# Three moves in an eight-layer kernel: a mask step behind the next pair minima, weight splits held back on GpSimd, router steps spread over attention

## The chip, the cores and the metric

The kernel runs on 1 core of one Trainium2 chip. The metric is the device time of one execution in microseconds (us). Engines are named as in the profile: PE (TensorE), ACT (ScalarE), DVE (VectorE), POOL (GpSimd, "Pool" in the text), SP (SyncE, which issues DMAs).

## The reference, cut to what matters

The network is four pairs of attention and feed-forward on x of 4 batches x 256 tokens x 128 features (1024 tokens, 8 tiles of 128), each pair with its own kind of attention and of experts.

```python
# layer 0 attention: 16 heads of 8, 256 queries, 64 context keys per batch, top 32 kept
scores = jnp.einsum('bhsd,bhnd->bhsn', Q, K) / SCALE
topk_scores, topk_indices = jax.lax.top_k(scores, 32)
sparse_weights = jax.nn.softmax(topk_scores, axis=-1)
...
# layer 2 attention: 16 heads of 64, 256 + 64 keys, of which the 64 are masked
weight = jax.nn.softmax(jnp.where(mask, q @ k.T, neg)); out = weight @ v @ Wout
# layer 2 feed-forward: 8 experts, top 2 of a softmax router; w = probs * mask / sum
h1 = gelu(nx @ up_W + up_b); experts 0,4 / 1,5 / 2,6 pass extra "special" layers
```

## The kernel before, in words

Each engine has one program written by hand as a sequence of calls (`pe_program`, `act_program`, `dve_program`, `pool_program`); what an engine does next is fixed by the order of the code, and engines wait for each other on semaphores.

**Layer 0 attention** (`Attention0`) goes through 8 tiles i = 0..7, two to a batch b. For tile i DVE forms minima of pairs of scores (`dve_pairs`, L627 and L628; it waits for the scores and the negated scores that ACT copies, L591 and L593), the row maximum (L639, L641), then for 32 short lists eight largest (L643), their removal (L646), the next eight (L650), and from these the threshold of each head (L653, L656). Pool compares the tile's scores with the threshold, group by group of 8 heads (L696, L700: `pool_compare`). PE transposes the comparisons and the exponentials (L540, L549) and counts ranks (L556, L557), and DVE masks the transposed exponentials with the count: that is `dve_probsT(i, g)`, L662, one step for each of two groups g = 0, 1 ("the two mask steps"). The two mask steps of tile i-1 stand in tile i's lists on DVE. When both tiles of a batch are masked, PE multiplies with the spread values (`pe_pv`, L567), after which Pool may spread the values of the next batch (`pool_values`, L685) and only then compares the next even tile, because its program has them in that order. PE makes the scores of tile i+1 (L523) behind the counts of group 0 of tile i-1. DVE ends the stage with four comparisons of tile 7 (L710), a split (L270) and the router (L758 and on).

**Layer 2 attention** (`Attention12`, which also serves layer 1) has 4 batches of 8 head pairs j. For each pair DVE adds the mask and takes the negated maxima (L1619, L1622), ACT takes exponentials (L1573), DVE copies a part of the transposed probabilities (L1628) and normalises the next pair (L1636, L1639), PE does scores, transposes and the product with the values (L1500, L1516, L1517, L1530). Between batches PE makes keys and queries (L1448, L1465) and DVE copies the keys out of PSUM (L1601). In the middle of batch 2 the normalisation that the next feed-forward needs is done for the first half of the tokens: statistics (L189, L192) at pair 0, r = (var)^-1/2 on Pool (L201 to L210), xhat on DVE (L217) at pair 1. In batch 3, behind pair 0, DVE runs the router of the first half (`Router.dve`, L760 to L803, a chain of small dependent steps, each waiting with `stepped()` for the one before) and `Split.dve` (L270).

**Pool's weight splits** (`pool_expert`, L1885 and L1887; `pool_spec`, L1896 and L1898) divide the float32 weights of feed-forward 2 into a rounded part and a rest. The first three (expert 0, special "0", expert 1: six instructions) stand right behind the attention's last input copy (L1431, L1432) in Pool's program, whenever that is.

Of the kernel before, what the change touches and what calls it, by code (L numbers as in the profile page):

```python
# [18 lines left out]
B, S, N, D = 4, 256, 64, 128  # L19
# [439 lines left out]
class Attention0:  # L459
# [171 lines left out]
    def dve_lists(self, dve, i):  # L631

        k, v, tt, s_top = self.k, self.k.nc.vector, i % TB, self.s_top
        base = self.PER * i
        wait(dve, s_top, base)
        self.dve_pairs(dve, i)
        wait(dve, self.s_e, i - 1)
        dve.wait_ge(self.s_lst, 2 * i + 2)
        v.tensor_reduce(k.nm[:, tt, :], k.lst[:, H0:self.LISTS, :], AX, ALU.min).then_inc(s_top, 1)  # L639
        dve.wait_ge(s_top, base + 1)  # L640
        v.tensor_scalar(k.nb[:, tt, :], k.nm[:, tt, :], self.scale, None, ALU.mult).then_inc(s_top, 1)  # L641
        for n in range(self.LISTS):
            v.max(k.top[:, n, 0:8], k.lst[:, n, :]).then_inc(s_top, 1)  # L643
        dve.wait_ge(s_top, base + self.TOP8)
        for n in range(self.LISTS):
            v.match_replace(k.w[:, n, :], k.top[:, n, 0:8], k.lst[:, n, :], imm_value=NEG).then_inc(s_top, 1)  # L646
        yield
        dve.wait_ge(s_top, base + self.CUT)
        for n in range(self.LISTS):
            v.max(k.top[:, n, 8:16], k.w[:, n, :]).then_inc(s_top, 1)  # L650
        yield
        dve.wait_ge(s_top, base + self.TOP16)
        v.scalar_tensor_tensor(k.least[:, :, :], k.top[:, H0:self.LISTS, :], -1.0, k.top[:, 0:H0, :], ALU.mult, ALU.max).then_inc(s_top, 1)  # L653
        dve.wait_ge(s_top, base + self.LEAST)
        wait(dve, self.s_cmp, 4 * (i - 1))
        v.tensor_reduce(k.thr[:, tt, :], k.least[:, :, :], AX, ALU.min).then_inc(s_top, 1)  # L656
# [57 lines left out]
class Router:  # L714
# [24 lines left out]

    def dve(self, dve, layer, half, bank=7):  # L740

        k, v = self.k, self.k.nc.vector
        n = 2 * layer + half
        ts = slice(HALF * half, HALF * half + HALF)
# [16 lines left out]
        dve.wait_ge(self.s_read, n + 1)  # L761
        for t in range(HALF):
            step(v.max(mx[:, t, :], lg[:, t, :]))
        stepped()
        if layer != 1:
            v.tensor_tensor(pr, lg, mx[:, :, 0:1].to_broadcast([P, HALF, E]), ALU.subtract).then_inc(self.s_sub, 1)
# [1 line left out]
            dve.sem_inc(self.s_sub, 1)  # L768
        for t in range(HALF):
            step(v.max_index(ix[:, t, :], mx[:, t, :], lg[:, t, :]))  # L770
        stepped()
        step(v.tensor_copy(ixf, ix[:, :, 0:2]))
        stepped()
        iota = const(k, "iota8").unsqueeze(1).to_broadcast([P, HALF, E])
        hit = lambda out, c: v.tensor_tensor(out, iota, ixf[:, :, c:c + 1].to_broadcast([P, HALF, E]), ALU.is_equal)
# [2 lines left out]
            return  # L778
        step(hit(comb, 0))
        if layer == 3:  # L780
            stepped()
            none = comb[:, :, E - 1:E]
            step(v.tensor_scalar(oh[:, :, 0:1], none, -2.0, 2.0, ALU.mult, ALU.add))
            step(v.tensor_tensor(comb[:, :, 0:1], comb[:, :, 0:1], none, ALU.add))
            stepped()
            v.memset(none, 0.0).then_inc(self.s_c, 1)
            return
        step(hit(oh, 1))
        stepped()
        step(v.tensor_tensor(comb, comb, oh, ALU.add))  # L790
        stepped()
        self.exps += 1
        dve.wait_ge(self.s_e, self.exps)
        if layer == 0:
            step(v.tensor_reduce(sm, pr, AX, ALU.add))
        step(v.tensor_tensor(comb, comb, pr, ALU.mult))
        stepped()
        if layer == 2:
            step(v.tensor_reduce(sm, comb, AX, ALU.add))
            stepped()  # L800
        step(v.reciprocal(sm, sm))
        stepped()
        v.tensor_tensor(comb, comb, sm.unsqueeze(2).to_broadcast([P, HALF, E]), ALU.mult).then_inc(self.s_c, 1)  # L803

# [589 lines left out]
class Attention12:  # L1394
# [125 lines left out]
    def pe_pv(self, pe, b, j):  # L1520
# [5 lines left out]
        for c in range(3):  # L1526
            r = P if c < 2 else N
            for hh in range(2):
                h = 2 * j + hh
                mm = k.nc.tensor.matmul(k.ps[64 * hh:64 * hh + 64, 7, 0:S], k.av[0:r, c, h * 64:(h + 1) * 64],  # L1530
                                        k.apt[0:r, j % 2, hh, c, :], start=(c == 0), stop=(c == 2))
        mm.then_inc(self.s_pv, 1)

    def oT_read(self, e, b, j):

# [1012 lines left out]
def act_attention12(k, act, a, own, following, layer):  # L2548
# [6 lines left out]
    for b in range(B):  # L2555
        for j in range(a.NP):
# [4 lines left out]
            a.act_probsT(act, b, j)  # L2561
            if j:
                a.act_oT(act, b, j - 1)
            if b == B - 1 and j == 0 and layer != 1:
                split.act(act, layer, following)
                rt.act(act, layer, 0)
        a.act_oT(act, b, a.NP - 1)
        if b + 1 < B:
            a.act_exps(act, b + 1, 0)
# [8 lines left out]
def dve_program(k, dve):  # L2578
# [9 lines left out]
    for i in range(a0.TILES):  # L2588
        b, second = i // TB, i % TB == 1
        lists = a0.dve_lists(dve, i)  # L2590
        next(lists)
        if i == 0:
            cx.dve_norm(dve)
            cx.dve_v0(dve)
            cx.dve_mask(dve)
        elif second and b:
            a0.dve_ctx(dve, b - 1)
        if i:
            a0.dve_probsT(dve, i - 1, 0)
        next(lists)  # L2600
        if i:
            a0.dve_probsT(dve, i - 1, 1)
        if i == a0.TILES - 2:
            norm.dve_stats(dve, N_F0, a0.ready)
        elif i == a0.TILES - 1:
# [4 lines left out]
            cx.dve_k3(dve)  # L2610
    last = a0.TILES - 1
    a0.dve_compare_last(dve)
    split.dve(dve, 0, N_F0)
    rt.dve(dve, 0, 0, 2)
    a0.dve_probsT(dve, last, 0)
# [136 lines left out]
def dve_attention12(k, dve, a, before, own, following, layer, routed):  # L2752
# [8 lines left out]
    for b in range(B):  # L2761
        for j in range(a.NP):
# [20 lines left out]
                norm.dve_xh(dve, following)  # L2783
            elif (b, j) == (3, 0) and routed:
                routed.dve_dispatch(dve, 0, PVB)
            elif (b, j) == (3, 0):
                rt.dve(dve, layer, 0, PVB)
                split.dve(dve, layer, following)
        if b + 1 < B:
            a.dve_maxes(dve, b + 1, 0)  # L2790
        a.dve_x(dve, b)
# [4 lines left out]
def pool_program(k, pool):  # L2796
# [46 lines left out]
    norm.pool(pool, N_A2)  # L2843
    pool_attention12(k, pool, a2, N_A2 + 1, N_F2, f1)

    f2.pool_expert(pool, 0)
    f2.pool_spec(pool, 0, "0")
    f2.pool_expert(pool, 1)
# [284 lines left out]
```

## Time and profile before

| what | value |
|---|---|
| median of 3 runs | 1133.93 us (1132.63 to 1135.32) |
| profiled execution, its own time | 1134.9 us |
| its span in the trace | 1133.1 us |
| PE busy | 960.8 us (85%) |
| DVE busy | 675.6 us (60%) |
| ACT busy | 486.2 us (43%) |
| POOL busy | 239.0 us (21%) |
| chain that ended last | PE 60%, DVE 20%, issue 6%, ACT 5%, POOL 5%, DMA 4% |
| granted clock of PE, mean | 0.92 |

Busy shares are averages over stages with different limits: in layer 0 attention (about 20 to 180 us of the span) PE waits and DVE works almost without a gap; layer 2 attention lies at about 560 to 718 us. Times in rows are us from the start of the span.

### The profile page before, as it was taken

How to read it: one execution, taken by the hardware profiler on the slowest of the kernel's cores; microseconds unless marked ns; L12 is line 12 of the kernel's file. 1: busy time of each engine (PE TensorE's matmuls, PEld its weight loads, DVE VectorE, ACT ScalarE, POOL GpSimd, SP SyncE). 2: the span in 40 equal slices, each digit the busy share in tenths (PEclk: the TensorE clock that was granted, in tenths of full speed). 3: DMA queues.
4: the chain of work that ended last, by engine and by line, in shares of the span. 5: the costliest groups of instructions: out<-in, count | busy, mean ns of one | idle time of the engine just before them, and what ended most of it. 6: DMA issues, size and time to landing. Idle time of an engine off the chain costs nothing.

```text
span 1133.1 us, 16996 instructions
## 1 busy us (share of the span) xinstructions
PE 960.8 (85%) x5887; PEld 719.0 (63%) x5894; DVE 675.6 (60%) x2619; ACT 486.2 (43%) x1179; POOL 239.0 (21%) x245
## 2 busy tenths in 40 slices
PE   3536558999999979889998798889898999987998
PEld 2323226999665558845564465678787788864896
DVE  3989896321666652277576849577814568146434
ACT  2454444534455535556664646423423043232321
POOL 4444561232000011210003100422133010111211
PEclk9676667999999989999999899989999899976999
DMA  7000000222000037640000000001012000000793
GB/s 275 19 1 1 1 1 12 83 75 103 1 1 1 1 129 225 227 165 1 1 1 1 1 1 1 1 1 56 1 57 75 1 20 8 13 29 13 252 331 112
DMA packets 30339, 64.99 MB, mean 57 GB/s; under 512 B 2728, under 2 KB 18992, under 8 KB 29360
## 3 DMA queue, kind: packets, MB, share of 16 engines
q1 hardware_dynamic: 28208, 59.69, 15.5%
q0 software_dynamic: 1024, 2.10, 0.6%
q10 hardware_dynamic: 1024, 2.14, 0.5%
q8 instruction: 47, 0.77, 0.3%
q14 instruction: 36, 0.29, 0.1%
HBM read 58.15 MB, written 5.77 MB: 56 GB/s over the span
## 4 chain that ended last, share of the span: by engine, by line
PE 60%; DVE 20%; issue 6%; ACT 5%; POOL 5%; DMA 4%; SPq 0%; POOLq 0%; DVEq 0%; ACTq 0%
PE ps L875 16%; PE ps L935 5%; PE ps L1530 5%; PE ps L1992 4%; PE ps L1500 3%; PE ps L1516 3%; DVE a_negmax L1622 3%; PE ps L1485 3%; PE ps L1448 2%; PE ps L1546 2%; PE ps L1190 2%; PE ps L1465 2%; PE ps L1349 2%; DVE a_probs L1639 2%; PE ps L523 2%
## 5 line engine op out<-in xcount | busy, mean ns | idle before, releaser
L1573 ACT ACTIVATE a_probs<-ps,a_negmax 128x320 f32<-128x320 f32 x192 | 99.3, 524 | 89.1 <-DVE a_negmax L1622 89.1
L1622 DVE TENSOR_REDUCE a_negmax<-ps 128x2 f32<-128x640 f32 x96 | 77.7, 822 | 26.9 <-PE ps L1500 19.8
L1500 PE MATMUL ps<-a_k,a_q 64*128 64x320 f32 x384 | 71.7, 481 | 22.6 <-ACT a_probs L1573 22.6
L1530 PE MATMUL ps<-a_probsT,a_v 128*64 128x256 f32 (+1 forms) x576 | 80.8, 398 | 4.9 <-ACT a_oT L1589 4.6
L2004 ACT ACTIVATE f_h<-ps,vecs_sb 128x512 f32<-128x512 f32 x64 | 44.1, 689 | 91.2 <-PE ps L875 91.0
L1516 PE MATMUL ps<-consts_sb,a_probs 128*128 128x128 f32 x384 | 71.0, 287 | 4.5 <-DVE a_probs L1639 2.1
L1639 DVE TENSOR_SCALAR a_probs<-a_probs,a_sums 128x320 f32<-128x320 f32 x192 | 66.9, 391 | 3.4
L1500 PEld LDWEIGHTS ps<-a_k,a_q 64*128 64x128 f32 x384 | 32.7, 191 | 55.3 <-ACT a_probs L1573 42.2
L201 POOL TENSOR_SCALAR r<-mv 128x4 f32<-128x4 f32 x16 | 3.2, 202 | 295.1 <-DVE mv L192 294.8
L1516 PEld LDWEIGHTS ps<-consts_sb,a_probs 128*128 128x128 f32 x384 | 47.7, 146 | 26.9 <-ACT a_probsT L1581 20.8
L2109 DVE SCALAR_TENSOR_TENSOR x_res<-ps,r_comb,x_res 128x128 f32<-128x128 f32 x64 | 18.0, 344 | 74.3 <-PE ps L1992 74.3
L1581 ACT ACTIVATE a_probsT<-ps 128x512 f32<-128x512 f32 x96 | 52.1, 601 | 21.4 <-PE ps L1517 21.4
L1530 PEld LDWEIGHTS ps<-a_probsT,a_v 128*64 128x64 f32 (+1 forms) x576 | 33.8, 136 | 41.9 <-issue 35.2
L935 PEld LDWEIGHTS ps<-wf_sb,f_h 128*128 128x128 f32 x512 | 59.5, 192 | 1.3
L935 PE MATMUL ps<-wf_sb,f_h 128*128 128x128 f32 x512 | 59.9, 275 | 0.0
L958 DVE SCALAR_TENSOR_TENSOR x_res<-ps,r_comb,x_res 128x128 f32<-128x128 f32 x64 | 18.0, 344 | 69.4 <-PE ps L935 65.2
L1992 PE MATMUL ps<-wf_sb,f_h 128*128 128x128 f32 x512 | 58.5, 275 | 0.0
L1992 PEld LDWEIGHTS ps<-wf_sb,f_h 128*128 128x128 f32 x512 | 58.0, 192 | 0.3
L945 ACT ACTIVATE f_h<-ps 128x512 f32<-128x512 f32 x64 | 37.2, 599 | 41.4 <-PE ps L875 37.9
L1517 PE MATMUL ps<-consts_sb,a_probs 128*64 128x128 f32 x192 | 53.8, 280 | 0.0
L875 PE MATMUL ps<-f_xT_low,f_w_high_r 128*128 128x512 f32 x128 | 52.7, 411 | 0.4 <-DVE a_probT L662 0.4
L875 PE MATMUL ps<-xhat_r,f_w_high_r 128*128 128x512 f32 x128 | 50.9, 398 | 0.0
(302 smaller groups left out, 2332.5 us busy)
## 6 DMA issues: line engine op xcount, KB each, us to landing
wf_sb<-wf_dram SPq DMA_DIRECT2D x24, 512.0 KB, 3.4
ws_sb<-wf_dram SPq DMA_DIRECT2D x16, 768.0 KB, 5.4
ws_sb<-wf_dram SPq DMA_DIRECT2D x22, 514.0 KB, 5.0
ws_sb<-ws_dram SPq DMA_DIRECT2D x4, 1024.0 KB, 6.3
wa_sb<-wf_dram SPq DMA_DIRECT2D x5, 768.0 KB, 6.4
routed_y<-wf_sb SPq DMA_DIRECT2D x8, 256.0 KB, 5.6
ws_sb<-ws_dram SPq DMA_DIRECT2D x4, 512.0 KB, 5.7
routed_x<-f_w_high SPq DMA_DIRECT2D x2, 704.0 KB, 11.8
```

The costliest lines, as they stand in the source:

```text
L875: mm = nc.tensor.matmul(out, w, x, start=(n == 0), stop=(n == len(passes) - 1))
L935: mm = k.nc.tensor.matmul(k.ps[:, 4 + u % 2, t * P:(t + 1) * P], k.h[:, u % 2, f, t * P:(t + 1) * P], w[:, F + f * P:F + (f + 1) * P], sta ...
L1500: k.nc.tensor.matmul(k.ps[:, m, 0:self.KEYS], k.aq[64 * hh:64 * hh + 64, j, qt * P:(qt + 1) * P], k.ak[64 * hh:64 * hh + 64, j, :], start= ...
L1516: k.nc.tensor.transpose(k.ps[:, 4 + hh, c * S + qt * P:c * S + (qt + 1) * P], prob[:, c * P:(c + 1) * P], const(k, "ident"))
L1517: mm = k.nc.tensor.transpose(k.ps[0:N, 6, hh * S + qt * P:hh * S + (qt + 1) * P], prob[:, S:self.KEYS], const(k, "ident"))
L1530: mm = k.nc.tensor.matmul(k.ps[64 * hh:64 * hh + 64, 7, 0:S], k.av[0:r, c, h * 64:(h + 1) * 64], k.apt[0:r, j % 2, hh, c, :], start=(c == ...
L1573: k.nc.scalar.activation(k.ap[:, slot, :], k.ps[:, m, 0:self.KEYS], ACT.Exp, bias=k.anm[:, slot:slot + 1], scale=1.0, accum_out=k.asm[:, s ...
L1581: k.nc.scalar.activation(k.apt[:, j % 2, hh, 0:2, :], k.ps[:, 4 + hh, :].rearrange("p (c q) -> p c q", c=2), ACT.Copy).then_inc(self.s_ta, 1)
L1622: v.tensor_reduce(k.anm[:, slot:slot + 2], k.ps[:, banks, 0:self.KEYS], AX, ALU.max, negate=True).then_inc(self.s_mx, 2)
L1639: v.tensor_scalar(k.ap[:, m, :], k.ap[:, m, :], k.asm[:, m:m + 1], None, ALU.mult).then_inc(self.s_pn, 1)
L1992: mm = k.nc.tensor.matmul(k.ps[:, 4 + d % 2, tt * P:(tt + 1) * P], h[:, half, f, tt * P:(tt + 1) * P], k.wf[:, e % 2, F + f * P:F + (f + 1 ...
L2004: m = a(k.h[:, half, f, :], src, ACT.Gelu, bias=v("up_b", 4 * FC, e * FC + f), scale=1.0)
```

## The change

Three edits, none of which adds or removes arithmetic.

1. Layer 0 attention: the second mask step of tile i-2 now stands in tile i, behind its pair minima and maximum (L641) and ahead of its lists; before, it stood in tile i-1 behind the second search of the lists. The normalisation of tile 7's slot (xhat) now comes ahead of the second search.
2. Pool waits, ahead of its first split for feed-forward 2, until PE has made the first keys of layer 2 attention's last batch (`keys_begun`).
3. In layer 2's last batch the router's steps on DVE are a generator, and one or two of them stand behind each head pair; the split follows at pair 1; ACT's exponential of the router moves from pair 0 to pair 3. Other layers run the same generator at once.

```diff
@@ dve_lists (Attention0)
         v.tensor_scalar(k.nb[:, tt, :], k.nm[:, tt, :], self.scale, None, ALU.mult).then_inc(s_top, 1)
+        yield
         for n in range(self.LISTS):
             v.max(k.top[:, n, 0:8], k.lst[:, n, :]).then_inc(s_top, 1)
...
             v.max(k.top[:, n, 8:16], k.w[:, n, :]).then_inc(s_top, 1)
-        yield
@@ Router
+    def dve_steps(self, dve, layer, half, bank=7):
...
             step(v.max(mx[:, t, :], lg[:, t, :]))
+        yield
         stepped()
...
+    def keys_begun(self, e, b):
+        e.wait_ge(self.s_k, self.K0 + self.NK * b + 1)
@@ act_attention12
-            if b == B - 1 and j == 0 and layer != 1:
-                split.act(act, layer, following)
-                rt.act(act, layer, 0)
+            if b == B - 1 and layer != 1:
+                if j == 0:
+                    split.act(act, layer, following)
+                elif j == 3:
+                    rt.act(act, layer, 0)
@@ dve_program
         next(lists)
+        if i > 1:
+            a0.dve_probsT(dve, i - 2, 1)
+        next(lists)
...
             a0.dve_probsT(dve, i - 1, 0)
-        next(lists)
-        if i:
-            a0.dve_probsT(dve, i - 1, 1)
...
     a0.dve_compare_last(dve)
+    a0.dve_probsT(dve, last - 1, 1)
@@ dve_attention12
-            elif (b, j) == (3, 0):
-                rt.dve(dve, layer, 0, PVB)
-                split.dve(dve, layer, following)
+            elif b == 3 and layer == 2:
+                if j == 0:
+                    steps = rt.dve_steps(dve, layer, 0, PVB)
+                elif j == 1:
+                    split.dve(dve, layer, following)
+                next(steps, None)
+                if j > 3:
+                    next(steps, None)
@@ pool_program
     pool_attention12(k, pool, a2, N_A2 + 1, N_F2, f1)
+    a2.keys_begun(pool, B - 1)
     f2.pool_expert(pool, 0)
```

The order of DVE's instructions in tile 2 of layer 0 attention, as a difference (lines of the second search and the lists shift by one in the changed file, so L643 and L644, L646 and L647, L650 and L651 are the same statements):

```order
 L641 TENSOR_SCALAR a_nb<-a_negmax 128x16
-L643 MAX a_top<-a_lists 128x8 x32
-L646 MATCH_REPLACE a_w<-a_top,a_lists 128x32 x32
-L662 SCALAR_TENSOR_TENSOR a_probT<-ps,a_probT 128x4x128
-L650 MAX a_top<-a_w 128x8 x32
-L662 SCALAR_TENSOR_TENSOR a_probT<-ps,a_probT 128x4x128
+L662 SCALAR_TENSOR_TENSOR a_probT<-ps,a_probT 128x4x128
+L644 MAX a_top<-a_lists 128x8 x32
+L647 MATCH_REPLACE a_w<-a_top,a_lists 128x32 x32
+L662 SCALAR_TENSOR_TENSOR a_probT<-ps,a_probT 128x4x128
+L651 MAX a_top<-a_w 128x8 x32
 L653 SCALAR_TENSOR_TENSOR a_least<-a_top 128x256
```

Two mask steps remain in the tile; the second one (group 1) moved from just ahead of L653 to just behind L641, and belongs to the tile before the last instead of the last.

Pool's program at the end of layer 2 attention's inputs, before:

```order
L1431 COPY a_in<-xT 128x256 [waits a12_v,a12_k,norm_xT]
L1432 COPY a_in<-c2T 128x64
L1885 CAST f_w_high_r<-wf_sb 128x512 [waits f2_w0]
L1887 TENSOR_TENSOR wf_sb_r<-wf_sb,f_w_high_r 128x512 [waits f2_split_high]
L1896 CAST f_ws_high<-ws_sb 128x2048 [waits f2_spec_0_loaded]
```

and now:

```order
L1447 COPY a_in<-xT 128x256 [waits a12_v,a12_k,norm_xT]
L1448 COPY a_in<-c2T 128x64
L1905 CAST f_w_high_r<-wf_sb 128x512 [waits f2_w0,a12_k]
L1907 TENSOR_TENSOR wf_sb_r<-wf_sb,f_w_high_r 128x512 [waits f2_split_high]
L1916 CAST f_ws_high<-ws_sb 128x2048 [waits f2_spec_0_loaded]
```

No instruction moved in Pool's own order; the first split waits for one semaphore more (a12_k, the keys).

DVE's program in layer 2's last batch from the end of pair 0 on, before (the router and the split in one piece):

```order
L760 COPY r_lg<-ps 128x32
L763 MAX r_mx<-r_lg 128x8 x4
L766 TENSOR_TENSOR r_pr<-r_lg,r_mx 128x32
L770 MAX_INDEX r_ix<-r_mx,r_lg 128x8 x4
...
L803 TENSOR_TENSOR r_comb<-r_comb,r_sm 128x32
L270 TENSOR_TENSOR f_xT_low<-xT,xhat_r 128x512
L1619 TENSOR_TENSOR ps<-ps,maskf 128x2x64
```

and now:

```order
L766 COPY r_lg<-ps 128x32
L769 MAX r_mx<-r_lg 128x8 x4
L1639 TENSOR_TENSOR ps<-ps,maskf 128x2x64
L1642 TENSOR_REDUCE a_negmax<-ps 128x2
...
L270 TENSOR_TENSOR f_xT_low<-xT,xhat_r 128x512
L773 TENSOR_TENSOR r_pr<-r_lg,r_mx 128x32
L777 MAX_INDEX r_ix<-r_mx,r_lg 128x8 x4
L1639 TENSOR_TENSOR ps<-ps,maskf 128x2x64
```

Two groups of router instructions now stand behind pair 0, the next two with the split behind pair 1, and the remaining eight behind pairs 2 to 6.

## Rows read from the trace of the kernel before

**Rows 1.** The page, busy us, share and instructions of each engine

```profile
PE 960.8 (85%) x5887; PEld 719.0 (63%) x5894; DVE 675.6 (60%) x2619; ACT 486.2 (43%) x1179; POOL 239.0 (21%) x245
```

**Rows 2.** Stretches of tiles 3, 5, 7: us, busy PE, PEld, DVE, ACT, POOL, clock

```profile
77.55:96.57 19.02, 9.56 (x65) 5.69 (x58) 18.74 (x139) 9.45 (x26) 10.28 (x7) 0.81 0.00 1
113.44:135.11 21.67, 12.53 (x65) 6.76 (x58) 17.47 (x138) 9.11 (x26) 10.30 (x7) 0.61 0.00 1
153.01:174.81 21.80, 10.20 (x59) 6.62 (x52) 21.52 (x142) 7.68 (x23) 18.00 (x17) 0.58 0.00 0
```

**Rows 3.** Idle of DVE ahead of L662, 55 to 152 us: releaser, us, times

```profile
  PE ps L557: 9.9, 5
```

**Rows 4.** Timeline: start, us, engine, line, operands, [idle before <-releaser]; two mask steps

```profile
59.58 0.69 DVE L662 SCALAR_TENSOR_TENSOR a_probT<-ps,a_probT 128x512 f32<-128x512 f32 x1 [2.61 <-PE ps L557]
...
133.60 0.69 DVE L662 SCALAR_TENSOR_TENSOR a_probT<-ps,a_probT 128x512 f32<-128x512 f32 x1 [3.93 <-PE ps L557]
```

**Rows 5.** Timeline of tile 5, which starts at 113.44

```profile
112.67 1.44 PE L567 MATMUL ps<-a_probT,a_vbd 128*32 128x256 f32 x16 [0.78 <-DVE a_probT L662]
...
115.64 0.46 DVE L643 MAX8 a_top<-a_lists 128x8 f32<-128x32 f32 x4
...
115.90 2.35 POOL L685 TENSOR_TENSOR a_vbd<-v,consts_sb 128x1024 f32<-128x1024 f32 x1 [10.35 <-PE ps L567]
...
124.54 0.63 PE L557 MATMUL ps<-a_gtT,a_count 128*128 128x512 bf16 x1 [0.30 <-issue]
...
131.33 0.59 ACT L593 ACTIVATE a_neg_sc<-ps 128x512 f32<-128x512 f32 x1
```

**Rows 6.** Timeline of tile 3, which starts at 77.55

```profile
78.84 2.34 POOL L685 TENSOR_TENSOR a_vbd<-v,consts_sb 128x1024 f32<-128x1024 f32 x1 [9.45 <-PE ps L567]
...
92.45 0.59 ACT L593 ACTIVATE a_neg_sc<-ps 128x512 f32<-128x512 f32 x1
```

**Rows 7.** Timeline of tile 7, which starts at 153.01

```profile
158.44 1.04 POOL L696 TENSOR_TENSOR a_over<-a_sc,a_threshold 128x512 f32<-128x512 f32 x1
...
167.38 0.68 DVE L662 SCALAR_TENSOR_TENSOR a_probT<-ps,a_probT 128x512 f32<-128x512 f32 x1
...
171.54 2.45 DVE L217 TENSOR_SCALAR xhat<-x_res,mv,r 128x128 f32<-128x128 f32 x4
```

**Rows 8.** Stretches of pairs in layer 2 attention's batch 2, columns as in rows 2

```profile
613.04:627.00 13.96, 7.14 (x50) 3.49 (x47) 13.68 (x18) 3.45 (x11) 13.28 (x12) 0.94 0.00 1
631.43:637.53 6.10, 6.10 (x34) 3.80 (x32) 4.34 (x13) 3.89 (x13) 0.00 (x0) 0.67 0.01 3
637.53:641.97 4.44, 4.44 (x36) 2.63 (x32) 4.16 (x11) 3.12 (x11) 0.00 (x0) 1.00 0.01 2
```

**Rows 9.** Timeline of the same place: DVE's xhat, Pool's first and last split

```profile
618.70 8.38 DVE L217 TENSOR_SCALAR xhat<-x_res,mv,r 128x128 f32<-128x128 f32 x4
...
616.51 0.72 POOL L1885 CAST f_w_high_r<-wf_sb 128x512 fp32r<-128x512 f32 x1
...
625.73 1.26 POOL L1887 TENSOR_TENSOR wf_sb_r<-wf_sb,f_w_high_r 128x512 fp32r<-128x512 f32 x1
```

**Rows 10.** Timeline: the same xhat step in feed-forward 0, Pool idle

```profile
196.04 1.12 DVE L217 TENSOR_SCALAR xhat<-x_res,mv,r 128x128 f32<-128x128 f32 x4 [1.44 <-POOL r L204]
```

**Rows 11.** Timeline in feed-forward 2: DVE reads PSUM while Pool splits

```profile
731.04 1.04 POOL L1896 CAST f_ws_high<-ws_sb 128x1024 fp32r<-128x1024 f32 x1
...
731.33 0.69 DVE L2053 TENSOR_TENSOR f_z<-ps,rows_sb 128x512 f32<-128x512 f32 x1 [3.79 <-PE ps L875]
```

**Rows 12.** Timeline of DVE as batch 3's keys begin

```profile
650.25 0.68 DVE L1639 TENSOR_SCALAR a_probs<-a_probs,a_sums 128x320 f32<-128x320 f32 x2
```

**Rows 13.** Timeline of DVE in the router, batch 3

```profile
681.86 0.19 DVE L775 TENSOR_TENSOR r_comb<-consts_sb,r_ixf 128x32 f32<-128x32 f32 x1
681.96 0.18 DVE L775 TENSOR_TENSOR r_oh<-consts_sb,r_ixf 128x32 f32<-128x32 f32 x1
682.18 0.19 DVE L790 TENSOR_TENSOR r_comb<-r_comb,r_oh 128x32 f32<-128x32 f32 x1
```

More of the change, by code:

```diff
@@ L740, in dve @@
     def dve(self, dve, layer, half, bank=7):
+        for _ in self.dve_steps(dve, layer, half, bank):
+            pass
+    def dve_steps(self, dve, layer, half, bank=7):
         k, v = self.k, self.k.nc.vector
@@ L770, in dve @@
             step(v.max_index(ix[:, t, :], mx[:, t, :], lg[:, t, :]))
+        yield
         stepped()
         step(v.tensor_copy(ixf, ix[:, :, 0:2]))
+        yield
         stepped()
@@ L780, in dve @@
         if layer == 3:
+            yield
             stepped()
@@ L784, in dve @@
             step(v.tensor_tensor(comb[:, :, 0:1], comb[:, :, 0:1], none, ALU.add))
+            yield
             stepped()
@@ L788, in dve @@
         step(hit(oh, 1))
+        yield
         stepped()
         step(v.tensor_tensor(comb, comb, oh, ALU.add))
+        yield
         stepped()
@@ L796, in dve @@
         step(v.tensor_tensor(comb, comb, pr, ALU.mult))
+        yield
         stepped()
@@ L799, in dve @@
             step(v.tensor_reduce(sm, comb, AX, ALU.add))
+            yield
             stepped()
         step(v.reciprocal(sm, sm))
+        yield
         stepped()
```

## The prediction, on record before the changed kernel ran

> **What bounds the kernel now.** I read the page first: PE is busy 85% of the span and DVE 60% [rows 1], so an average says "PE". Then I cut the span into stages. The edits touch two of them, and both are DVE's. In layer 0 attention I cut at the start of each tile's pair minima; tiles 3, 5 and 7 take 19.02, 21.67 and 21.80 us with DVE busy 18.74, 17.47 and 21.52, and PE at most 12.53 [rows 2]. What is not busy is seen in the waits ahead of the mask step L662: 9.9 us in five waits, all for PE's rank count L557 [rows 3], and every one ahead of a second mask step. The longest are 2.61 in tile 1 and 3.93 in tile 5 [rows 4]; the other three lie in the even tiles 2, 4 and 6 and make 9.9 - 2.6 - 3.9 = 3.4. In layer 2 attention an undisturbed pair takes 4.44 us with DVE busy 4.16, and one pair of batch 2 takes 13.96, DVE busy all but 0.28 of it [rows 8]. The reader is to see there that busy is not the same as working: the xhat step, 1.12 us when Pool is idle [rows 10], lasts 8.38, and it ends when Pool's last split does, 625.73 + 1.26 = 626.99 [rows 9].
>
> **Pool's splits held back.** The disturbed pair should take 4.44 and about 1.1 for xhat (the statistics of the same norm lie ahead of the stretch). It took 13.96 [rows 8, 10], so 13.96 - 5.5 = 8.4 us come back: 7.3 on xhat and the rest on the normalisations L1639 just ahead. PE stood meanwhile, and its granted clock is 0.67 in a later pair, which takes 6.10 instead of 4.44 [rows 8]: another 1.7 us, which go when PE isn't left standing. Together 10.1. Nothing else holds that pair: PE is busy 7.14 of 13.96.
>
> The splits take 626.99 - 616.51 = 10.5 us of Pool [rows 9] and now begin with the first keys of batch 3. That is at about the time of the last L1639 row of batch 2 (650.25 to 650.93) [rows 12], since DVE's first key copy follows it. One or two instructions of the kind that was held may still meet the first, short split: 0 to 1.3 us (its two instructions last 0.72 and, by the like row, 1.26 [rows 9]). I take 0.5, since only half the row lies beside the split. Behind it DVE copies keys out of PSUM for some 8 us, then waits, takes maxima out of PSUM and copies out of PSUM. The nearest row of such an instruction beside a split is L2053, which reads PSUM, starts 0.3 into a Pool cast and takes its usual 0.69 [rows 11]. So I price them at nothing; the bound above is the first rival. The splits end 50 us ahead of feed-forward 2. Queued behind Pool's wait are only the splits and the norm of the last half, which needs batch 3's output anyway.
>
> No row here shows a plain copy out of PSUM beside a long split. On this the Trainium skill, GPSIMD Engine Reference, Key points, says that GpSimd shares its SBUF interfaces with VectorE, with contention for instructions in a 2-port mode or with two SBUF inputs, which a copy out of PSUM is not. By it these copies cost nothing.
>
> **The router spread.** DVE does the same small steps. In one piece each waits for the one before, and starts come 0.22 apart (681.96 to 682.18); two that don't depend come 0.10 apart (681.86 to 681.96) [rows 13]. Of the chain's waits some five to seven are now met by a pair's work in between, at 0.12 each: 0.6 to 0.8. One stall of about 3.5 us of router and split in one pair also becomes several of 0.2 to 1, which leaves PE's clock alone; the like loss after xhat was 1.7 [rows 8], here the hole is 0.4 as long, so I take 0.5 (0 to 0.7 is the bound). Sum 1.1 (0.6 to 1.5). The Trainium skill, VectorE: DVE Perf Modes, The DRAIN you can't avoid, says that a semaphore between two DVE instructions costs nothing extra. By that rule the first 0.7 is nothing, and the sum would be 0.5; the row speaks for the 0.12. ACT's exponential at pair 3 stands ahead of what DVE needs it for at pair 4, so it delays nobody.
>
> **The mask step moved.** In tile 1 the wait of 2.61 and the step itself, 0.69 [rows 4], go: -3.3, since the negated scores, DVE's next wait, come ahead of that count in PE's and ACT's order. In tiles 2, 4, 6 one second mask step leaves and one comes, and the waits go: -3.4. The count that was late now has a tile's start to arrive.
>
> In odd tiles something is late next. The product L567 needs the moved step, which now stands 2.2 us into the tile (tile 5: L643 at 115.64, start 113.44 [rows 2, 5]) instead of ahead of it. What follows is a chain: mask step 2.2 + 0.7; L567 to Pool's start 115.90 - 112.67 = 3.2 [rows 5] (1.6 at twice the clock); spreading of values 2.3 [rows 5, 6]; so Pool compares the even tile from 8.5 us into the tile on (6.8 at best), where it began at 118.2 - 113.4 = 4.8. From there to the end of the negated scores that the next pair minima need were 131.92 - 118.2 = 13.7 us in tile 5 and 93.04 - 81.2 = 11.9 in tile 3 [rows 5, 6]: 20.4 to 22.2 after the start, 18.7 at best. DVE's own work is 21.67 - 3.93 = 17.7 in tile 5, so it waits ahead of L627 instead of L662. I take 21.2 for tile 3 (was 19.02: +2.2; bounds -0.3 to +3.2) and 21.6 for tile 5, which was at the slow end already (was 21.67: -0.1; bounds -3.0 to +0.5).
>
> In tile 7 Pool's compare began at 158.44, and the first mask step ran at 167.38 = start + 14.4 [rows 7]. Its count comes 125.17 - 118.2 = 7.0 after the compare starts [rows 5]. The compare moves from start + 5.4 by 3.7 (tile 5) or more, to about 10; the count is there at 17, so the mask step comes 2.6 later. xhat, 2.45 beside Pool's casts [rows 7], meets more of them, as it comes while Pool still has six splits ahead: +0.8. One mask step is outside the tile now but ahead of the split and router. Together +3.4 (1.5 to 4.5) at the stage's end.
>
> Sum: -3.3 - 3.4 + 2.2 - 0.1 + 3.4 = -1.2 (with all bounds one way -8.5, the other +1.5). It is most of the waits given back.
>
> **Total.** -1.2 - 10.1 + 0.5 - 1.1 = -11.9. The profiled execution had 1134.9, 1.0 above the median of the runs; taken from the median 1133.93 it gives **1122.0**. Nothing between the stages hangs on absolute time: weights for feed-forward 2 were in SBUF when Pool split them at 616, so a shift passes on.
>
> **The rivals.**
> - *Layer 0 gains in full.* L567 runs at the fast clock and Pool's chain is short: -8.5 there instead of -1.2, 1114.7. For it: tile 3's granted clock is 0.81. Against: 0.61 and 0.58 in the others [rows 2], and PE idles for 3 us ahead of L567 now.
> - *Key copies are held too.* If Pool's splits hold copies out of PSUM, the six splits hold six copies to 10.5 us and two more come at 1.4, instead of some 7.6 for all eight, and PE's clock falls: +3 to +7 us, so 1125 to 1129. Against it: L2053 [rows 11].
> - *The hold wasn't worth its length.* PE or ACT would have made DVE wait in that pair anyway, and only half of the 10.1 comes back: 1127. Against: PE busy 7.14 of 13.96 [rows 8].
> - *Slower.* The chain mask step, L567, values, compare, scores makes each odd tile so long that it eats all else. The rest gains 3.3 + 3.4 + 9.6 + 1.1 = 17.4; slower by 0.2% (2.3 us) needs 19.7, or 6.6 in each odd tile, where my worst are 3.2, 0.5 and 4.5. It would give 1136 and more; it decides if L567 starts 4 us later than I say.
>
> **How the numbers follow.** As summed 0.68; layer 0 in full 0.14; key copies held 0.08; hold worth half 0.07; slower 0.03. The range 1116 to 1128 takes in the bounds of the likeliest, half of the second and nearly all of the third and fourth. 0.2% is about what a measurement of this kernel tells from no change. Faster by more: 0.68 + 0.14 + 0.08 + 0.04 = 0.94; within: the rest of the fourth, 0.03; slower 0.03.
>
> **What would show it.** Right: xhat of batch 2 at about 1.1 us and no pair of batch 2 above 6; Pool's six splits beside the key copies, these at 0.5; batch 3's pairs at 4.5 to 5.3 each; in layer 0 no wait ahead of the second mask step, but waits of 3 to 4 us ahead of L627 after tiles 3 and 5, and Pool's compare some 8.5 into odd tiles. Wrong: key copies longer than 0.5 beside splits, tile 3 under 19.5, or a router chain as long in sum as before.

## The result, and the profile after

The changed kernel takes 1126.24 us (median of 8 runs, 1122.19 to 1129.97) against 1133.95 of the kernel before (8 runs, 1131.07 to 1138.96), a ratio of 0.9926 with a 95% interval of 0.9901 to 0.9951: 8.4 us faster, 5.6 to 11.2. On record was 1122.0 in a range of 1116 to 1128. The profiled execution had 1125.29, with a span of 1123.4.

The page of the changed kernel, busy us, share and instructions of each engine, and its chain that ended last:

```profile
PE 958.3 (85%) x5894; PEld 716.4 (64%) x5894; DVE 663.9 (59%) x2619; ACT 485.6 (43%) x1179; POOL 240.0 (21%) x245
...
PE 60%; DVE 22%; issue 5%; POOL 5%; ACT 4%; DMA 3%; SPq 0%; DVEq 0%; POOLq 0%; ACTq 0%
```

Against [rows 1] it is DVE's busy time that moved, 675.6 to 663.9, with the same 2619 instructions: those that had been held count as busy. PE's went from 960.8 to 958.3 and Pool's from 239.0 to 240.0. To see where, I cut both traces at seven places and read the differences, after less before: up to tile 0's pair minima +2.4, from there to the last reciprocal of the sums (L669) +2.2, to batch 2's statistics in layer 2 attention -0.6, to batch 3's first key copy -9.8, to the last half's statistics -1.6, feed-forward 2 -0.5, the rest -1.7. Sum -9.6 of a span that is 9.7 shorter. The first of these is no effect of the change: DVE waits for the second load of x, 5.67 us instead of 3.02.

```profile
14.02 0.87 DVE L189 BATCH_NORM_STATS2 stat<-x_res 128x6 f32<-128x128 f32 x4 [5.67 <-DMA x_res<-x_dram]
```

**Layer 2 attention.** Windows of the changed kernel's batch 2, the pair with xhat and an undisturbed one (columns as in [rows 2]), and then its timeline: xhat, and the end of the batch with Pool's first splits.

```profile
617.05:622.50 5.45, 4.71 (x34) 2.51 (x32) 5.17 (x18) 3.45 (x11) 3.09 (x6) 1.00 0.00 2
626.93:631.37 4.44, 4.33 (x32) 2.63 (x32) 4.16 (x12) 3.45 (x13) 0.00 (x0) 1.00 0.00 0
```

```profile
621.47 1.11 DVE L217 TENSOR_SCALAR xhat<-x_res,mv,r 128x128 f32<-128x128 f32 x4
...
644.09 1.04 DVE L1659 TENSOR_SCALAR a_probs<-a_probs,a_sums 128x320 f32<-128x320 f32 x2
644.28 0.67 POOL L1905 CAST f_w_high_r<-wf_sb 128x512 fp32r<-128x512 f32 x1 [23.72 <-PE ps L1464]
...
648.23 4.54 POOL L1918 TENSOR_TENSOR ws_sb_r<-ws_sb,f_ws_high 128x2048 fp32r<-128x2048 f32 x1
648.45 0.49 DVE L1621 COPY a_k<-ps 128x320 f32<-128x320 f32 x1 [0.91 <-PE ps L1464]
```

The pair that took 13.96 [rows 8] takes 5.45, its xhat 1.11 instead of 8.38 [rows 9], and the next pairs 4.43 to 4.44 at a clock of 1.00. At the new place two normalisations meet the first split and take 1.04 instead of 0.68 [rows 12]. Behind them a key copy takes 0.49 in the middle of a 4.54 us subtraction, and waits for PE, not for Pool.

**Layer 0 attention.** Windows of tiles 3, 5 and 7, of the comparisons (L710 to L270) and from there to L669; then DVE's waits from 55 to 176 us.

```profile
76.03:98.83 22.80, 12.16 (x64) 6.03 (x64) 17.56 (x138) 7.70 (x23) 12.34 (x9) 0.55 0.00 1
115.29:135.98 20.69, 9.87 (x64) 5.27 (x64) 17.57 (x139) 7.70 (x23) 10.53 (x8) 0.75 0.00 0
152.67:176.12 23.45, 11.17 (x67) 6.52 (x68) 19.10 (x143) 7.29 (x22) 16.27 (x15) 0.63 0.00 1
176.12:180.75 4.63, 3.94 (x21) 3.32 (x22) 4.63 (x6) 1.61 (x3) 2.89 (x2) 0.50 0.00 0
180.75:192.81 12.06, 10.20 (x69) 6.60 (x68) 4.59 (x27) 7.03 (x13) 0.00 (x0) 0.78 0.01 2
```

```profile
DVE a_probT L662 <- PE ps L557: 9.3, 3, 4.0
DVE a_lists L627 <- ACT a_neg_sc L593: 2.6, 2, 2.2
```

DVE waits 9.3 + 2.6 = 11.9 us, where it waited 9.9 [rows 3]. The second mask step no longer waits; three first ones do, those of the odd tiles. How tile 3 comes to 22.80 is in its timeline, which starts at 76.03:

```profile
78.22 0.69 DVE L662 SCALAR_TENSOR_TENSOR a_probT<-ps,a_probT 128x512 f32<-128x512 f32 x1
...
78.97 1.94 PE L567 MATMUL ps<-a_probT,a_vbd 128*32 128x256 f32 x16 [3.38 <-DVE a_probT L662]
...
82.72 2.34 POOL L685 TENSOR_TENSOR a_vbd<-v,consts_sb 128x1024 f32<-128x1024 f32 x1 [14.16 <-PE ps L567]
85.02 1.04 POOL L696 TENSOR_TENSOR a_over<-a_sc,a_threshold 128x512 f32<-128x512 f32 x1
...
92.02 0.69 DVE L662 SCALAR_TENSOR_TENSOR a_probT<-ps,a_probT 128x512 f32<-128x512 f32 x1 [2.74 <-PE ps L557]
...
98.14 0.59 ACT L593 ACTIVATE a_neg_sc<-ps 128x512 f32<-128x512 f32 x1
98.83 0.69 DVE L627 TENSOR_TENSOR a_lists<-ps,a_sc 128x512 f32<-128x512 f32 x1 [2.23 <-ACT a_neg_sc L593]
```

PE idles 3.38 us for the moved step; Pool's compare begins 9.0 us into the tile; negated scores end 13.7 behind it. The same compare began at 81.2 - 77.6 = 3.6 us into the tile before [rows 2, 6].

At the stage's end something stands that the prediction did not have. Four comparisons that took 2.42 from the first to the split take 4.03 and the moved step 0.6, since two of them now lie beside Pool's last split for feed-forward 0 and its addition:

```profile
176.18 1.76 POOL L928 TENSOR_TENSOR wf_sb_r<-wf_sb,f_w_high_r 128x512 fp32r<-128x512 f32 x1
176.73 1.76 DVE L710 TENSOR_TENSOR a_gt<-a_sc,a_threshold 128x512 bf16<-128x512 f32 x1
177.90 1.17 POOL L678 TENSOR_TENSOR x_res<-x_res,a_y 128x256 f32<-128x256 f32 x1
178.41 1.21 DVE L710 TENSOR_TENSOR a_ge<-a_sc,a_threshold 128x512 bf16<-128x512 f32 x1
```

### The profile page after: what moved, and what is told of

The parts are those of the page before. It is cut to its first block, busy times and chain, and to the rows that moved or that the text cites. A ratio compares the mean times of both kernels' runs of the same rounds, so it can differ in the third digit from the quotient of the medians.

```text
span 1123.4 us, 17004 instructions
## 1 busy us (share of the span) xinstructions
PE 958.3 (85%) x5894; PEld 716.4 (64%) x5894; DVE 663.9 (59%) x2619; ACT 485.6 (43%) x1179; POOL 240.0 (21%) x245
## 4 chain that ended last, share of the span: by engine, by line
PE 60%; DVE 22%; issue 5%; POOL 5%; ACT 4%; DMA 3%; SPq 0%; DVEq 0%; POOLq 0%; ACTq 0%
PE ps L891 15%; PE ps L951 5%; PE ps L1546 5%; PE ps L2012 5%; PE ps L1365 3%; DVE a_negmax L1642 3%; PE ps L1206 3%; PE ps L1516 3%; PE ps L1501 3%; PE ps L1532 3%; PE ps L1464 2%; PE ps L1566 2%; DVE a_probs L1659 2%; PE ps L1481 2%; ACT a_probs L1593 1%
## 5 line engine op out<-in xcount | busy, mean ns | idle before, releaser
L1532 PE MATMUL ps<-consts_sb,a_probs 128*128 128x128 f32 x384 | 68.2, 280 | 5.8 <-ACT a_probsT L1601 2.8
```

The source lines that it names most:

```text
L1532: k.nc.tensor.transpose(k.ps[:, 4 + hh, c * S + qt * P:c * S + (qt + 1) * P], prob[:, c * P:(c + 1) * P], const(k, "ident"))
```

## The experiments

Two theories stand against each other. **Mine after the traces:** the hold gives all, the router a little, and the mask step costs 2 to 3 us, because the product L567 became late. **The rival, my sum on record:** the mask step gives 1.2, and its +2.2 in the trace is one execution's chance, as the x load is. "Stage" below is the stretch from tile 0's pair minima to L669, which holds neither the x load nor any later stage.

**One edit of the three at a time.** The kernel before with only edit 2 (e1_hold), only edit 1 (e2_mask), only edit 3 (e3_router), and with edits 2 and 3 (e4_hold_router). Their diffs are the parts of the change above:

```diff
@@ e1_hold
+    a2.keys_begun(pool, B - 1)
     f2.pool_expert(pool, 0)
@@ e2_mask
         next(lists)
+        if i > 1:
+            a0.dve_probsT(dve, i - 2, 1)
+        next(lists)
...
-        next(lists)
-        if i:
-            a0.dve_probsT(dve, i - 1, 1)
```

> The kernel before with one edit of the three: Pool's first splits wait for the last batch's first keys. Theory (GpSimd's splits held xhat and its neighbours, and nothing else bounded that pair): -9.8 us, as the stretch from batch 2's pair 1 to batch 3's first key copy read in the two traces, so a ratio near 0.991 and some 1124. Rival (part of the change's gain came from the router spread or from layer 0): -6 or less. In the trace xhat of batch 2 at 1.1, key copies at 0.49, layer 0 as before (from tile 0's first pair minima to the last reciprocal of the sums 163.3).

> The kernel before with one edit of the three: the second mask step behind the next tile's maximum. Theory from the two traces (the waits come back as longer odd tiles, and the stage's end meets Pool's splits): the stretch from tile 0's first pair minima to the last reciprocal of the sums goes from 163.3 to about 165.5, so +2 and 1136. Rival, my sum on record: -1.2, so 1133, and the stretch 162.1. The time alone hardly tells 3 us apart; the stretch does.

> The kernel before with one edit of the three: the router's steps spread over batch 3's pairs. Theory: -1.1 to -1.2, the time within the measurement of before; the stretch from batch 3's first mask addition to the end of the last normalisation shorter by 1.2. Rival (a semaphore between two DVE steps costs nothing): -0.5.

> The changed kernel without the moved mask step (the other two edits). Theory: -9.8 and -1.2 without layer 0's +2, so 11 us under before, 1123, and 2 to 3 us under the changed kernel. Rival, my sum on record: the moved mask is worth -1.2, so this one is 1 us over the changed kernel.

| kernel | median, us | ratio to before (1135.48), interval | stage |
|---|---|---|---|
| e1_hold | 1125.66 | 0.9915 (0.9888 to 0.9942) | 163.23 |
| e2_mask | 1138.28 | 1.0022 (1.0005 to 1.0040) | 166.19 |
| e3_router | 1133.75 | 0.9995 (0.9973 to 1.0017) | 163.21 |
| e4_hold_router | 1123.80 | 0.9897 (0.9865 to 0.9928) | 160.01 |

The hold alone is worth 0.0085 x 1135.5 = 9.7 us (6.6 to 12.7). The mask step alone makes the kernel slower, by 2.5 us (0.6 to 4.5), and its stage is 2.9 longer. The rival falls. The router alone can't be told from nothing by time. Without the mask step, e4_hold_router is 3 us under the changed kernel by ratio, as the theory had it, but the two intervals overlap, and its profiled execution was lucky: its stage took 160.0, the others' 163.2. The order there is the same; tiles 5 and 7 took 20.1 and 20.3, where the kernel before has 21.7 and 21.8, and the granted clock in tile 5 was 0.75 instead of 0.61.

Windows of the whole stage, before and with the mask step alone, and of the kernel e5_even that follows:

```profile
24.90:188.22 163.32, 90.48 (x452) 53.70 (x460) 145.07 (x1145) 77.41 (x214) 76.71 (x63) 0.67 0.03 12
```

```profile
24.80:190.99 166.19, 89.83 (x452) 51.64 (x460) 143.97 (x1145) 77.08 (x214) 77.78 (x63) 0.66 0.04 13
```

```profile
23.36:179.56 156.20, 90.17 (x459) 52.60 (x460) 143.98 (x1145) 77.15 (x214) 76.97 (x63) 0.68 0.06 19
```

All engines do the same work in nearly the same busy time in 156, 163 and 166 us: the stage is set by the order of waits, and within the old order it still varied from 160.0 to 163.3.

**Is it the late product?** In e5_even the mask step moves for even tiles only. An odd tile's second step keeps its old place in the next, even tile, and so the product is not late.

```diff
-        if i > 1:
+        if i > 1 and not second:
             a0.dve_probsT(dve, i - 2, 1)
...
             a0.dve_probsT(dve, i - 1, 0)
+        next(lists)
+        if i and not second:
+            a0.dve_probsT(dve, i - 1, 1)
```

The two mask-step calls belong to tiles i-2 and i-1, and the second one stands ahead of the thresholds L653 again.

> The changed kernel, with the second mask step moved for even tiles only: odd tiles' second mask step stands again ahead of the thresholds of the next (even) tile, so that the product with the spread values starts as early as in the kernel before. Theory (what the moved step gives back is the late product, Pool's late values and compare, and the scores behind them in PE's order): tile 1 keeps its 3 us, tile 5 loses its wait of 3.9 down to what the scores allow, about 3, tiles 2, 4 and 6 get a step of 0.6 and their waits of 3.4 in sum back, tiles 3, 5 and 7 lose one of 0.6; the stretch from tile 0's first pair minima to the last reciprocal is 157 to 159 instead of 165.5 to 166.2, so 1118 to 1120. Rival (the layer is bound by DVE's or PE's own chain, whatever the place of the step): within 2 us of the changed kernel, and tile 3 stays above 20.5.

It took 1120.65, ratio 0.9876 (0.9846 to 0.9906), where the changed kernel has 0.9926: some 5.7 us better. The same edit is worth 9.0 us from e6_first to e7_even_first and 8.8 us from e9_special to e10_even_special below, both measured side by side and with intervals that don't overlap. Against the old order (e4_hold_router, 0.9897) it is only 2.4 us by time, inside the intervals. The stage takes 156.20, and 156.9 to 158.2 in the three later kernels with this edit. Tile 3 in its timeline, starting at 73.22 (L663, L686 and L697 are L662, L685 and L696):

```profile
71.71 0.69 DVE L663 SCALAR_TENSOR_TENSOR a_probT<-ps,a_probT 128x512 f32<-128x512 f32 x1 [0.55 <-PE ps L557]
...
72.46 1.93 PE L567 MATMUL ps<-a_probT,a_vbd 128*32 128x256 f32 x16 [0.78 <-DVE a_probT L663]
...
76.18 2.34 POOL L686 TENSOR_TENSOR a_vbd<-v,consts_sb 128x1024 f32<-128x1024 f32 x1 [11.53 <-PE ps L567]
78.48 1.04 POOL L697 TENSOR_TENSOR a_over<-a_sc,a_threshold 128x512 f32<-128x512 f32 x1
...
90.47 0.69 DVE L627 TENSOR_TENSOR a_lists<-ps,a_sc 128x512 f32<-128x512 f32 x1
```

The compare is at 5.3 us into the tile instead of 9.0, and the tile takes 17.25. Tile 5 takes 18.54 and tile 7 20.06, against 21.67 and 21.80 before. The placement of one step is all that changed, and the rows show the mechanism: product, values and compare are early again.

**What does Pool hold, and how long?** e8_pairs holds Pool's splits back further, until PE has done the first product with the values of batch 3, so that they lie beside plain pairs.

```diff
-        e.wait_ge(self.s_k, self.K0 + self.NK * b + 1)
+        e.wait_ge(self.s_pv, self.G0 + self.NP * b + j + 1)
```

> The changed kernel, with Pool's three splits held back further, until PE has done the first product with the values of batch 3: they then lie beside two or three of batch 3's pairs and no xhat. It tells what is held. Theory (every DVE step that takes SBUF to SBUF is held, so the normalisations of pairs too, four in a pair): 4 us slower than the changed kernel (3 to 7), with normalisations of 1 to 2 us instead of 0.68 for two, and 1130; mask additions, maxima and copies out of PSUM keep their times. Rival (only xhat, a 128-wide step, is held, or the splits cost nothing anywhere but there): no slower than the changed kernel.

It took 1136.06, ratio 1.0012 (0.9990 to 1.0034): the hold's whole gain is gone, 9.8 us over the changed kernel and more than I said. The timeline of e8_pairs:

```profile
678.16 1.98 POOL L1916 CAST f_ws_high<-ws_sb 128x2048 fp32r<-128x2048 f32 x1
...
678.31 0.15 DVE L1656 RECIPROCAL a_sums<-a_sums 128x2 f32<-128x2 f32 x1
...
678.50 6.39 DVE L1659 TENSOR_SCALAR a_probs<-a_probs,a_sums 128x320 f32<-128x320 f32 x2
...
680.21 4.49 POOL L1918 TENSOR_TENSOR ws_sb_r<-ws_sb,f_ws_high 128x2048 fp32r<-128x2048 f32 x1
```

and the second of the two normalisations by itself:

```profile
680.24 4.65 DVE L1659 TENSOR_SCALAR a_probs<-a_probs,a_sums 128x320 f32<-128x320 f32 x1
```

Two normalisations that take 0.68 take 6.39. The first starts beside the cast and lets the second start only 0.1 behind the cast's end (680.14); the second starts 0.03 behind the subtraction and ends 0.2 behind it. Each is held by one Pool instruction. A small reciprocal passes beside the cast. So xhat was not special: what counts is whether a step of this kind lies beside the splits. My theory that every step from SBUF to SBUF is held was too wide, since the reciprocal is such a step. The Trainium skill, SBUF — State Buffer, SBUF: two separate sides, calls the port pair that GpSimd and VectorE share an exclusive lock, held for the whole instruction; the trace agrees, with 4.65 beside a Pool instruction of 4.49, for a step that else takes 0.39.

**The same contention in feed-forward 2.** In the changed kernel four normalisations at its start (L2042) lie beside Pool's next splits and take 9.41, where the same four take 1.08 later:

```profile
724.24 9.41 DVE L2042 TENSOR_SCALAR f_z<-x_res,mv,r 128x128 f32<-128x128 f32 x4
```

e6_first puts them ahead of xhat, and so ahead of the splits; e7_even_first has the edits of e5_even and e6_first.

```diff
+    f2.dve_first(dve, 0)
     norm.dve_xh(dve, N_F2 + 1)
     dve.wait_ge(k.s_rows, 16)
     f2.dve_row(dve, 0, 0, 0, 0)
-    f2.dve_first(dve, 0)
```

> The changed kernel, with one more edit in feed-forward 2: the four normalisations of the first half's rows and the addition behind them stand ahead of the last half's xhat, so ahead of Pool's next splits, which wait for xhat. In the changed kernel these four last 9.41 beside the splits, where their like later in the stage last 1.08, and PE idles 5.7 us. Theory (they are held by GpSimd's splits): 1.1 instead of 9.4, PE's idle of 5.7 mostly gone, and some of its slow clock, against 1.7 us more ahead of xhat where DVE had 3.5 idle: -5 to -7, so 1119 to 1121. Rival (these four are slow for themselves, or Pool's splits, 1.7 us later, become what PE waits for): -1 or less.

> The edits of the last two together, as a version that may beat both kernels. Theory: they lie in different stages and add up, -7 and -6 from the changed kernel: 1112 to 1114. Rival: what one gives the other loses (a later stage waits for a transfer at a fixed time): no better than the better of the two.

e6_first took 1125.25, ratio 0.9907 (0.9878 to 0.9936), so 2 us under the changed kernel's 0.9926, which the time alone can't tell from nothing; feed-forward 2, from the last half's statistics to attention 3's, takes 259.31 and in e7_even_first 257.46, against 261.1 to 262.5 in eight of the nine traces with the old order (260.3 in e4_hold_router). e7_even_first took 1117.02, ratio 0.9828 (0.9797 to 0.9859), 5.4 us under e5_even, where I had said 1112 to 1114. Most of what I expected of e6_first did not come, and its timeline says why for a part: the four normalisations are free of some 8 us of hold, but a step behind them moved into the splits instead. A cast of 128x8, which takes 0.17 elsewhere, takes 3.90.

```profile
731.36 4.60 POOL L1918 TENSOR_TENSOR ws_sb_r<-ws_sb,f_ws_high 128x2048 fp32r<-128x2048 f32 x1
732.09 3.90 DVE L780 CAST r_ixf<-r_ix 128x8 f32<-128x8 uint32 x1
```

So e9_special moves the splits instead of DVE's steps, into two gaps, at batch 3's keys and behind the normalisations of its pair 0, where DVE waits or has only steps that read PSUM; e10_even_special adds e5_even's edit.

```diff
     f2.pool_expert(pool, 1)
+    f2.pool_spec(pool, 0, "1a")
+    f2.pool_spec(pool, 0, "1b")
+    a2.normalised(pool, B - 1, 0)
+    f2.pool_spec(pool, 0, "2")
     norm.pool(pool, N_F2 + 1)
-    norm.hatted(pool, N_F2 + 1)
-    for name in ("1a", "1b", "2"):
-        f2.pool_spec(pool, 0, name)
```

(`normalised` waits for the four normalisations of a pair.) e11_no_spread is e10_even_special without edit 3, and e12_changed_again the changed kernel once more on the same chip.

> The changed kernel, with Pool's three splits of the special weights that it still did at the start of feed-forward 2 (13.5 us) moved up into the gaps of batch 3's keys: 1a and 1b right behind expert 1's (654.7 to 661.7 by the changed kernel's trace, where DVE has nothing from SBUF to SBUF until 662.31), and 2 behind the normalisation of batch 3's pair 0 (663.9 to 670.4, the next such step of DVE is at 671.4). Theory (a DVE step from SBUF to SBUF is held to the end of Pool's instruction, one with an operand in PSUM is not): nothing is held in the gaps, the stretch from the first key copy to the last half's statistics stays at 68.8 or 70.3, feed-forward 2 has its four normalisations at 1.1 instead of 9.4 and no 3.9 anywhere: -5.7 of PE's idle and 1 to 3 of slow clock, so -6 to -8 on the stretch from there to attention 3's statistics (261.2), and 1119 from the changed kernel's 1126. Rival (what the earlier run showed, where only the place was changed and 2 came back: something behind it waits then): -2.

> The last kernel with the mask step moved for even tiles only. Theory: two stages, so -6 and -7 from the changed kernel: 1113, 2 to 4 us below the best so far (1117.0). Rival (what is gained early is lost to a later wait): no better than 1117.

> The last kernel with the router and the split in one piece again. In the traces so far the spread took 1.2 us off the stretch from batch 3's first maximum to its last normalisation, in all six kernels that have it; but the stretch behind it, to the last addition, was 12.0 instead of 10.4 in four of the seven, by PE's clock, and 10.4 in all three without it. Theory A (the spread's gain is real, the slow end is chance): this kernel is 1.2 slower in that stretch, 0.3 to 1.2 in all. Theory B (the spread brings the slow end about): 10.4 here, and no slower in all.

> The changed kernel again, beside the three above on one chip, and for a second profile: what of the first one is the kernel's and what is the run's. Expected: 1126; the stretch of layer 0 at 166.2 (three kernels with the same order have it, the first profile had 165.5), the first stretch, which waits for x, anywhere from 22.4 to 27.3, and either 10.4 or 12.0 behind the last normalisation of batch 3.

| kernel | median, us | ratio to before (1136.15), interval | stage | feed-forward 2 |
|---|---|---|---|---|
| e9_special | 1122.89 | 0.9891 (0.9863 to 0.9919) | 165.72 | 257.17 |
| e10_even_special | 1114.12 | 0.9814 (0.9783 to 0.9844) | 157.64 | 252.59 |
| e11_no_spread | 1113.93 | 0.9811 (0.9780 to 0.9843) | 156.86 | 256.42 |
| e12_changed_again | 1129.40 | 0.9937 (0.9911 to 0.9962) | 165.00 | 261.69 |

In e9_special nothing is held in the gaps (the batch's stretch stays at 68.74) and the four normalisations take 1.11:

```profile
723.02 1.11 DVE L2046 TENSOR_SCALAR f_z<-x_res,mv,r 128x128 f32<-128x128 f32 x4
```

Feed-forward 2 is 4.5 shorter than in e12_changed_again, and the kernel 5.2 by ratio (0.0046 x 1136), with intervals that just overlap; 6 to 8 was expected. All three kernels with this placement lie below all nine with the old one in that stage, 252.6 to 257.2 against 260.3 to 262.5, but differ by 4.6 among themselves. e12_changed_again came 3 us above the 1126 that I expected, with a ratio of 0.9937 for 0.9926 before. e10_even_special is the best version together with e11_no_spread: 21 us under the kernel before, 14 under the changed one. That the router spread makes no difference in e11_no_spread is taken up below.

## Why the prediction was right, and where its size was off

The direction and the range held, and the hold, which is most of the gain, held by its mechanism; the sum was 3.5 us too good (11.9 against 8.4). The step that was mis-sized is the mask step: "Sum: -3.3 - 3.4 + 2.2 - 0.1 + 3.4 = -1.2". It has the wrong sign, and what came lies beyond its outer bound of +1.5. The stage takes 163.2 to 163.3 in three traces with the old order (160.0 in e4_hold_router) and 165.0 to 166.5 in six with the new one: +2 to +3, and +2.5 by time. By its terms, in e2_mask, which has this edit alone:

| term | on record | before, e2_mask | measured |
|---|---|---|---|
| tile 1 | -3.3 | 18.16, 15.07 | -3.1 |
| tiles 2, 4, 6 | -3.4 | 51.23, 48.81 | -2.4 |
| tile 3 | +2.2 | 19.02, 21.00 | +2.0 |
| tile 5 | -0.1 | 21.67, 22.80 | +1.1 |
| tile 7 to the split L270 | +3.4 | 24.22, 28.19 | +4.0 |
| split to L669 | none | 10.99, 12.29 | +1.3 |
| sum | -1.2 | 163.32, 166.19 | +2.9 |

- **Tiles 1 to 6.** The terms were right in kind. The even tiles gave 1.0 less, 0.8 of it in tile 6: L641, 0.17 when free, is held beside Pool's compare in both orders, but before, the first list maximum started 0.09 behind it all the same, and now the moved step starts 0.89 behind it (below, the first row is of e2_mask, the others of the kernel before). Tiles 3 and 5 together take 43.8 (43.5 in the changed kernel's profile) instead of my 42.8. Which of them is the longer goes with PE's clock: tile 3 took 21.0 in three traces of this order at a clock of 0.68, 22.8 in two at 0.55 and 20.4 in one at 0.75. The compare at 8.5 came at 9.0 and 8.8.

```profile
135.13 0.98 DVE L641 TENSOR_SCALAR a_nb<-a_negmax 128x16 f32<-128x16 f32 x1
...
137.22 0.59 DVE L641 TENSOR_SCALAR a_nb<-a_negmax 128x16 f32<-128x16 f32 x1
137.31 0.51 DVE L643 MAX8 a_top<-a_lists 128x8 f32<-128x32 f32 x1
```

- **Where the waits show.** I said 3 to 4 us ahead of L627. It is 2.23 at most, because a like wait, 2.5 to 4.0, stands ahead of the first mask step of each odd tile, which I had seen for tile 7 only. Their sum is what the chain sets; its place is DVE's order.
- **The stage's end.** Two things were left out. Comparisons are held beside Pool, +1.6. Against that, tile 7 is 1.0 less late than I said: its first mask step comes 3.1 later instead of 2.6, but xhat takes 1.6 instead of 2.45, where I had added 0.8. And the last two counts and the product behind the split take 1.0 to 1.6 more in the six traces, priced at nothing. PE's granted clock there is 0.78 in the changed kernel's profile against 0.81. How much of this is the clock, and how much the later start of tile 7's compare chain, is open.
- **Pool's splits.** "-10.1 + 0.5": the stretch from batch 2's statistics to batch 3's first key copy went from 38.7 to 39.0 (three traces) to 29.05 to 29.08 (ten traces), and the key stretch behind it from 13.49 to 13.05: -10.2 against my -9.6. The new place cost 0.36 on the normalisations, and nothing on key copies, 0.49 each. Pairs of batch 2 beyond the first run at clock 1.00, so the 1.7 for PE's clock was right too. The rival of held key copies fell at the row at 648.45, the rival of half the worth by e1_hold, and the rival of layer 0 in full by e2_mask.
- **The router.** "Sum 1.1". From batch 3's first maximum to its last normalisation before and after:

```profile
664.34:710.47 46.13, 41.71 (x270) 25.02 (x268) 35.75 (x108) 30.25 (x91) 0.00 (x0) 0.96 0.00 1
```

```profile
658.10:703.04 44.94, 41.02 (x270) 23.98 (x268) 34.87 (x108) 30.20 (x91) 0.00 (x0) 1.00 0.01 1
```

 That is -1.2, and the stretch is 44.92 to 44.94 in nine of ten traces with the spread (e8_pairs has its splits in it) and 46.04 to 46.91 in four without. The pairs say what it is made of. Here are pairs 2 and 3 before, then pair 2 after (columns as in [rows 2]; the clock is the third number from the end):

```profile
683.78:688.22 4.44, 1.94 (x8) 0.81 (x8) 4.16 (x12) 3.12 (x11) 0.00 (x0) 0.83 0.00 0
688.22:693.30 5.08, 5.08 (x34) 3.20 (x32) 4.35 (x12) 3.78 (x13) 0.00 (x0) 0.82 0.00 0
...
674.52:680.55 6.03, 5.42 (x42) 3.29 (x40) 5.40 (x23) 3.57 (x12) 0.00 (x0) 1.00 0.00 1
```

 Before, pair 1 has router and split and takes 7.98, 3.5 over 4.44, and pair 3 is 0.64 over it at a slow clock. After, no pair is slowed by the clock, and pairs 1 to 6 are 3.0 over it in sum, with 6.03 in one of them, beyond my 5.3. So 0.6 of the 1.2 is the clock and 0.55 DVE's own steps. The other traces without the spread say the same: less what pair 3 has over 4.44 (0.56 to 1.43), all four stretches are 45.48 to 45.49, which is 0.55 above those with it. The 0.55 is what is left after a new wait of 0.46 in pair 2, and the router's last step now stands behind the stretch. But the stretch behind it takes 12.0 instead of 10.4 in five of those ten, as in e3_router, where the clock is 0.86 instead of 1.00:

```profile
706.48:718.49 12.01, 10.24 (x69) 7.33 (x70) 1.47 (x5) 4.27 (x9) 0.00 (x0) 0.86 0.00 1
```

 So half of the profiled executions lose 1.6 of PE's clock right behind the gain of 1.2, and the four without the spread don't. On average that leaves -0.4, which fits e3_router (-0.6, with an interval of 5 us) and e11_no_spread (no difference). Whether the spread brings the slow clock about is not shown: none in four could be chance.
- **The semaphore rule.** By the Trainium skill, VectorE: DVE Perf Modes, The DRAIN you can't avoid, only 0.5 of this term would come, all of it from the clock. The trace doesn't agree: the clock gave 0.6, and DVE's own steps another 0.55 on top. How much of this is the semaphore and how much the dependence between the steps was not measured apart.

With the measured terms, +2.9 - 10.2 - 0.4 = -7.7, inside the interval of 5.6 to 11.2. The slower rival had its mechanism right (mask step, product, values, compare, scores), but each odd tile grew by 1 to 4 us and not by 6.6. That the time fell well inside the range is no luck of errors that cancel: the hold alone is 10.2 of it, and it was 0.6 off.

## What to carry to other kernels

When a step is moved later to hide its wait, follow what it feeds through every queue behind it: the product that freed Pool's buffer was worth more than the wait, and moving the step only where nothing hangs on it (even tiles) turned +3 us of the stage into -5 to -7 (156.2 to 158.2 in four traces, against 163.2 in three of the four with the old order). When a GpSimd stream of long SBUF instructions is placed, look for a stretch in which VectorE only reads PSUM or waits; moving VectorE's step away lets the next one fall into the same hole. A stage whose engines are all equally busy in 156, 163 and 166 us is a matter of order, and its own stretch in the trace tells more than the run's time, in which the load of x alone varies by 5; but it takes more than one trace of each order, since one order gave 160.0 to 163.3 and the other 165.0 to 166.5.

## What the runs showed of the hardware

- One instruction can be held for the whole of its neighbour: a 128x8 cast took 3.90 us and a 128x320 normalisation 4.65 us, each to the end of a GpSimd subtraction of 128x2048 (4.60 and 4.49). A comparison of 128x512 with two operands in SBUF took 1.76 instead of 0.69 beside a subtraction of 128x512. Copies and additions that read PSUM, a reciprocal of 128x2 and the small maxima kept their times beside the same instructions.
- The time until tile 0 has its scores, which waits for the second load of x, was 22.4 to 27.3 us in fourteen profiled executions of kernels that are the same up to there. The stretch from L669 to batch 2's statistics, with no edit in it, was 422.9 to 429.5.
- The same instructions in the same order take different times by PE's clock: 10.42 at 1.00 and 12.01 at 0.86 at the end of layer 2 attention, and 20.4 at 0.75, 21.0 at 0.68 or 22.8 at 0.55 for tile 3 of layer 0.
